# Top-4 selection finished by GpSimd during the attention, eight buffers in the projections, and rows of maxima turned in the score banks

**Trace summary.** How to read it: one execution, slowest core, us unless ns; L and a number is a source line. 1 busy time by engine, 2 the same in 40 slices (tenths; PEclk the granted TensorE clock), 3 DMA queues, 4 the chain that set the end, 5 groups by cost and what they waited for, 6 DMA issues and landing times. The chain is left out here.

```text
span 1315.9 us, 28105 instructions
## 1 busy us (share of the span) xinstructions
PE 1192.4 (91%) x8402; PEld 594.6 (45%) x8403; DVE 1006.0 (76%) x1539; ACT 752.2 (57%) x1568; POOL 537.8 (41%) x827
## 2 busy tenths in 40 slices
PE   5987856996889999999999999999899999997998
PEld 2543422332233333333333333333478788784665
DVE  5576778895679999999999999996155555554888
ACT  4543520484568888888888888888633333331000
POOL 6875753445532313233232322311167666672000
PEclk9987985697789999999999999999999999998999
DMA  6455533265423332343323333230377676663775
GB/s 217 154 152 193 170 102 102 97 233 184 102 79 108 89 98 75 85 109 88 100 68 94 101 92 91 77 86 27 108 220 232 207 214 197 201 188 134 230 234 169
DMA packets 119320, 181.22 MB, mean 138 GB/s; under 512 B 32449, under 2 KB 80961, under 8 KB 117314
## 3 DMA queue, kind: packets, MB, share of 16 engines
q1 hardware_dynamic: 103874, 138.03, 36.0%
q0 software_dynamic: 15360, 42.04, 9.4%
HBM read 99.18 MB, written 80.29 MB: 136 GB/s over the span
## 5 line engine op out<-in xcount | busy, mean ns | idle before, releaser
L1025 DVE TENSOR_REDUCE mx<-pm 128x1 f32<-128x1024 f32 x512 | 623.2, 1225 | 53.8 <-PE pm L1075 53.3
L999 ACT ACTIVATE pr<-pst 128x512 f32<-128x512 f32 x1024 | 556.5, 596 | 162.6 <-PE pst L1092 115.4
L1075 PE MATMUL pm<-kt,qt 48*128 48x512 f32 x1024 | 392.7, 468 | 21.4 <-DVE mx L1025 21.4
L1092 PE MATMUL pst<-qt,kt 50*128 50x512 f32 x1024 | 384.9, 456 | 0.0
L1104 PE MATMUL po<-pr,vt 128*17 128x256 f32 x4096 | 328.4, 393 | 10.0 <-ACT osb L1009 9.6
L1075 PEld LDWEIGHTS pm<-kt,qt 48*128 48x128 f32 x1024 | 159.3, 196 | 246.7 <-DVE mx L1025 169.3
L1257 POOL DMA_INDIRECT s_y<-ys_c,slot_c x144 | 140.1, 973 | 84.9 <-issue 46.9
L1104 PEld LDWEIGHTS po<-pr,vt 128*17 128x17 f32 x4096 | 69.2, 96 | 202.9 <-issue 126.2
L1092 PEld LDWEIGHTS pst<-qt,kt 50*128 50x128 f32 x1024 | 155.9, 190 | 11.0 <-ACT pr L999 10.3
L916 POOL CAST mp<-mx 128x16 fp32r<-128x16 f32 x32 | 6.3, 197 | 356.7 <-DVE mx L1025 356.4
L1334 PE MATMUL c_pG<-w13s,xt_c 128*128 x576 | 149.3, 382 | 0.1
(11 more groups left out here) (191 smaller groups left out, 1207.0 us busy)
## 6 DMA issues: line engine op xcount, KB each, us to landing
xg<-s_xg SPq DMA_DIRECT2D x144, 128.5 KB
yg<-s_y SPq DMA_DIRECT2D x32, 512.0 KB, 3.8
s_q<-stg SPq DMA_DIRECT2D x32, 256.0 KB
s_k<-stg SPq DMA_DIRECT2D x32, 256.0 KB
kt<-s_k SPq DMA_DIRECT2D x32, 256.0 KB
qt<-s_q SPq DMA_DIRECT2D x64, 128.0 KB
s_o<-osb SPq DMA_DIRECT2D x32, 256.0 KB, 5.2
w13s<-w SPq DMA_DIRECT2D x1, 4608.0 KB
```

The costliest lines, as they stand in the source:

```text
L999: nc.scalar.activation(pr[:, (k % 2) * 4 + ORDER[i], :], pst[bank(gg, k, i)][:, :], ACT.Exp, scale=SCALE).then_inc(exp_ok, 1)
L1025: nc.vector.tensor_reduce(mx[:, half, col:col + 1], pm[slot][:, :, :].rearrange("p a n -> p (a n)"), AX.X, ALU.max).then_inc(mx_free, 1)
L1075: mm = pe.matmul(pm[slot][:, kk, :], qt[buf][rows, half, pair, qi * P:(qi + 1) * P], kt[buf][rows, pair, kk * 512:(kk + 1) * 512], start=T ...
L1092: pe.matmul(pst[bank(buf, k, i)][:, :], kt[buf][rows, pair, kc * P:(kc + 1) * P], qt[buf][rows, half, pair, :], start=True, stop=True)\
```

**Old kernel.**

| what | value |
|---|---|
| median (lowest to highest) of 3 runs | 1314.46 us (1314.2 to 1324.44) |
| the profiled execution, and its span | 1318.26 us, 1315.9 us |
| busy PE / DVE / ACT / POOL | 1192.4 / 1006.0 / 752.2 / 537.8 us |
| stage A, stage B, stages C and D (from the timeline) | 0 to 206, 206 to 948, 948 to 1316 us |
| maxima (L1025 DVE TENSOR_REDUCE mx<-pm) | 512 of 1225 ns, idle before them 53.8 us |
| exponentials (L999 ACT ACTIVATE pr<-pst) | 1024 of 596 ns, idle before them 162.6 us |

**Task.**

```python
def reference(x, W_qkv, b_qkv, W_out, b_out, w_gate, w1_e, w3_e, w2_e, w1_s, w3_s, w2_s):
    # x [4, 1024, 256]; 16 heads of 16; 16 experts in 4 groups, F = 128, 2 shared
    xn = _layernorm(x)
    return x + _L0_attn_ref(xn, W_qkv, b_qkv, W_out, b_out) + _L0_ffn_ref(xn, w_gate, ...)

def _L0_attn_ref(x, ...):                       # q, k rotated (RoPE)
    attn = softmax(einsum('bhqd,bhkd->bhqk', q, k) * scale)
    out = einsum('bhqk,bhkd->bhqd', attn, v)
    return out.transpose(0, 2, 1, 3).reshape(B, T, C) @ W_out + b_out

def _gate(x, w_gate):                           # T = 4096 tokens, E = 16, G = 4
    scores = sigmoid(x @ w_gate.T)
    sv = scores.reshape(T, G, E // G)
    group_scores = top_k(sv, 2)[0].sum(-1)
    top_groups = top_k(group_scores, 2)[1]
    masked = where(allowed[:, :, None], sv, -inf).reshape(T, E)
    _, idx = top_k(masked, 4)
    w = take_along_axis(scores, idx, axis=1)
    return w / (w.sum(-1, keepdims=True) + 1e-06), idx

def _L0_ffn_ref(x, ...):
    weights, idx = _gate(x, w_gate)
    combine = (one_hot(idx, E) * weights[..., None]).sum(1)
    g = silu(einsum('th,efh->tef', x, w1_e)); u = einsum('th,efh->tef', x, w3_e)
    routed = einsum('tef,ehf,te->th', g * u, w2_e, combine)
    return routed + _swiglu(x, w1_s, w3_s, w2_s)
```

**Modification.** The routing on VectorE ends with the test against the fourth largest score; the tests, the scores and the counts of all batches are kept (`over`, `tied`, `sc`, `room`). The rest of it (which ties are taken, the number of each choice, the weights) runs on GpSimd in stage B, once for all 32 tiles. The buffers of `vst`, `xn` and `xt` go from 2, 4 and 4 to 8 each. Rows of maxima are turned into a `pst` bank instead of a `pm` bank, as entries of the same ring, and copied out by ScalarE instead of VectorE. The planning on GpSimd is dealt out over five half groups and the sending of tiles starts in the second pair of groups, two tiles to a half group until it has caught up.

```diff
-        vst = sb("vst", [P, 2, H, VW])
-        xn = sb("xn_a", [P, 4, C])
-        xt = sb("xt_a", [P, 4, CC, P])
+        vst = sb("vst", [P, TPB, H, VW])
+        xn = sb("xn_a", [P, TPB, C])
+        xt = sb("xt_a", [P, TPB, CC, P])
...
-                need(act, v_out[t % 2], (b * TPB // 2 + t // 2) * 16)
-                nc.scalar.activation(vst[:, t % 2, :, 0:D],
+                need(act, v_out[t], b * 16)
+                nc.scalar.activation(vst[:, t, :, 0:D],
...
-                for piece in {3: (0, 1), 4: (2, 3), 5: (4, 5), 6: (6,), 7: (7,)}.get(t, ()):
-                    route(nc, dve, own, gb, keep, b, piece, ex_ok, ex_used, sel_ok, passed_dve)
+                if t >= 3:
+                    route(nc, dve, own, gb, keep, b, t - 3, ex_ok, ex_used, passed_dve)
...
-ROOT_LINKS, ROUTE_LINKS = 6, 42
+ROOT_LINKS, ROUTE_LINKS = 6, 22
...
     if piece == 4:
         fourth = bc(gb["top"][:, :, TOPK - 1:TOPK], [P, TPB, E])
-        tt(gb["a"][:, :, PAD:], gb["ms"][:], fourth, ALU.is_gt)
-        tt(gb["bq"][:, :, PAD:], gb["ms"][:], fourth, ALU.is_equal)
-        own.link(v.tensor_reduce(gb["cnt"][:], gb["a"][:, :, PAD:], AX.X, ALU.add))
-        own.link(v.tensor_scalar(gb["cnt"][:], gb["cnt"][:], -1.0, float(TOPK), ALU.mult, ALU.add))
-    if piece == 5:
-        running_count(v, own, gb, "bq")
...
-    if piece == 6:
-        running_count(v, own, gb, "a")
...
-    if piece == 7:
...
+        over = keep["over"][:, rows, PAD:]
+        tt(over, gb["ms"][:], fourth, ALU.is_gt)
+        tt(keep["tied"][:, rows, PAD:], gb["ms"][:], fourth, ALU.is_equal)
+        own.link(v.tensor_reduce(keep["room"][:, rows], over, AX.X, ALU.add))
+        own.link(v.tensor_copy(keep["sc"][:, rows, :], sc))
+
+def running_count(g, own, bufs, src):
+    for sh, dst in ((1, "ca"), (2, "cb"), (4, "ca"), (8, "rank")):
+        to = bufs[dst][:] if dst == "rank" else bufs[dst][:, :, PAD:]
+        own.link(g.tensor_tensor(to, src[:, :, PAD:], src[:, :, PAD - sh:PAD - sh + E], ALU.add))
+        src = bufs[dst]
+
+def choose(nc, own, plan, keep, sel_ok):
+    g, over, tied, rank = nc.gpsimd, keep["over"], keep["tied"], plan["rank"]
...
+    running_count(g, own, plan, tied)
+    own.link(g.tensor_tensor(rank[:], rank[:], keep["room"][:].unsqueeze(2).to_broadcast([P, NT, E]), ALU.subtract))
+    own.link(g.tensor_scalar(flat(rank), flat(rank), 0.0, 0.0, ALU.is_le, ALU.add))
+    own.link(g.tensor_tensor(rank[:], rank[:], tied[:, :, PAD:], ALU.mult))
+    own.link(g.tensor_tensor(over[:, :, PAD:], over[:, :, PAD:], rank[:], ALU.add))
+    g.tensor_copy(keep["sel"][:], over[:, :, PAD:]).then_inc(sel_ok, 1)
+
+def number_choices(nc, own, plan, keep, ws_ok):
+    g, over, rank, mk = nc.gpsimd, keep["over"], plan["rank"], keep["mk"]
+    running_count(g, own, plan, over)
+    for n in range(TOPK):
+        own.link(g.tensor_scalar(mk[:, :, n, :], rank[:], n + 1.0, 0.0, ALU.is_equal, ALU.add))
+    own.link(g.tensor_tensor(mk[:], mk[:], over[:, :, PAD:].unsqueeze(2).to_broadcast([P, NT, TOPK, E]), ALU.mult))
+    own.link(g.tensor_tensor(keep["sc"][:], keep["sc"][:], over[:, :, PAD:], ALU.mult))
+    own.link(g.tensor_copy(rank[:], keep["sc"][:]))
+    halve(nc, own, rank[:], E)
+    g.tensor_scalar(plan["ws"][:], rank[:, :, 0], 1.0, 1e-6, ALU.mult, ALU.add).then_inc(ws_ok, 1)
+
+def weigh_choices(nc, own, plan, keep, rws_ok):
+    g, shape = nc.gpsimd, [P, NT, TOPK, E]
+    own.link(g.tensor_tensor(plan["prod"][:], keep["mk"][:], keep["sc"][:].unsqueeze(2).to_broadcast(shape), ALU.mult))
+    halve(nc, own, plan["prod"][:], E)
...
 # stage B, GpSimd
-            plan_counters(nc, planned, plan, counters_ok)
-            wait_alone(pool, keep_ok, 2, passed)
-            plan_totals(nc, planned, plan, keep, tot_ok)
+            choose(nc, planned, plan, keep, sel_ok)
+            wait_alone(pool, sel_ok, 1, passed)
...
             split(0, 0, 15)
-            plan_offsets(nc, planned, plan, nt_ok, sums_ok)
-            plan_pads(nc, planned, plan, keep, pads_ok, inside_ok)
+            number_choices(nc, planned, plan, keep, ws_ok)
+            plan_counters(nc, planned, plan, counters_ok)
...
+            def planning(i):
+                if i == 0:
+                    wait_alone(pool, keep_ok, 2, passed)
+                    plan_totals(nc, planned, plan, keep, tot_ok)
+                if i == 1:
+                    plan_offsets(nc, planned, plan, nt_ok, sums_ok)
+                    plan_pads(nc, planned, plan, keep, pads_ok, inside_ok)
+                if i == 2:
+                    plan_places(nc, planned, plan, keep)
+                if i >= 3:
+                    send_pads(i - 3)
...
-                        if isinstance(j, int) and j == 0:
-                            tiles = [(n, n % 2, n // 2) for n in range(3 * i - 6, 3 * i - 3) if i > 1]
+                        if isinstance(j, int) and j < 3:
+                            tiles = [(n, n % 2, n // 2) for n in range(8 * j - 10 + 2 * i, 8 * j - 8 + 2 * i) if n >= 0]
...
                         if half or not final(g):
                             split(2 * g + 2 - half, half, place(g, SWITCH - 1 if half else SWITCH + 7, 1))
-                        if isinstance(j, int) and j == 0 and i < 2:
-                            if i == 0:
-                                wait_alone(pool, keep_ok, 2, passed)
-                                plan_places(nc, planned, plan, keep)
-                            else:
-                                send_pads()
+                        if isinstance(j, int) and 4 * j + i < 5:
+                            planning(4 * j + i)
+                        if isinstance(j, int) and j == NG // 2 - 1 and i == 2:
+                            weigh_choices(nc, planned, plan, keep, rws_ok)
...
 # stage B, ScalarE
+            def take_rows(at, slot, half, sent):
+                act.wait_ge(st_ok, at + 1)
+                need(act, mrow_in[half], 32 * sent)
+                nc.scalar.activation(mrow[:, half, :], pst[slot][0:16 * PARTS, 0:P], ACT.Copy).then_inc(exp_ok, 1)
...
 # stage B, VectorE
-            def maxrows(use, slot, half, sent):
-                dve.wait_ge(mx_full, use + 1)
-                need(dve, mrow_in[half], 32 * sent)
-                nc.vector.tensor_copy(mrow[:, half, :], pm[slot][0:16 * PARTS, 0, 0:P]).then_inc(mx_free, 1)
...
-                if use == FIRST_ROWS - 3:
-                    dve.wait_ge(tot_ok, 1)
-                    plan_counts(nc, planned, plan, keep, counters_ok, nt_ok)
...
+                        if isinstance(g, int) and g == 0 and k == 13:
+                            dve.wait_ge(tot_ok, 1)
+                            plan_counts(nc, planned, plan, keep, counters_ok, nt_ok)
...
 # stage B, TensorE
-            def turn_rows(slot, use, half, n):
-                need(pe, mx_free, use - 1)
+            def turn_rows(slot, at, half, n):
+                need(pe, exp_ok, at - 2)
                 pe.wait_ge(mp_ok, n + 1)
-                pe.matmul(pm[slot][0:16 * PARTS, 0, 0:P], mp[:, half, :, :, :].rearrange("p u a c -> p (u a c)").bitcast(F32),
-                          ident[:], start=True, stop=True).then_inc(mx_full, 1)
+                pe.matmul(pst[slot][0:16 * PARTS, 0:P], mp[:, half, :, :, :].rearrange("p u a c -> p (u a c)").bitcast(F32),
+                          ident[:], start=True, stop=True).then_inc(st_ok, 1)
...
-            pe.matmul(pst[2][:, :], keep["ones"][:], sel, start=True, stop=True)
-            pe.matmul(po[:, :], keep["below"][:], sel, start=True, stop=True).then_inc(pre_ok, 1)
             pe.wait_ge(qk_in[0], LOAD)
...
+                if use == AHEAD - 2:
+                    pe.wait_ge(sel_ok, 1)
+                    pe.matmul(pst[2][:, :], keep["ones"][:], sel, start=True, stop=True)
+                    pe.matmul(po[:, :], keep["below"][:], sel, start=True, stop=True).then_inc(pre_ok, 1)
```

More of the change, by code:

```diff
@@ L234, in first_loads @@
                         sp.wait_ge(st_out[i], STORES * 16)
-                        sp.wait_ge(v_out[i], TPB // 2 * 16)
+                    for i in range(TPB):
+                        sp.wait_ge(v_out[i], 16)
                     load_keys(sp, s_k, first["kt"][0], 0, first["qk_in"])
@@ L334, in _ @@
             own.link(v.memset(gb["lt4"][:], 0.0))
-            for n in ("bq", "a", "c", "ex2"):
-                own.link(v.memset(gb[n][:, :, 0:PAD], 0.0))
+            for n in ("over", "tied"):
+                own.link(v.memset(keep[n][:, :, 0:PAD], 0.0))
             for g in range(1, G):
                 own.link(v.memset(gb["lt4"][:, g, 0:g], 1.0))
-            for n in range(TOPK):
-                own.link(v.memset(gb["kth"][:, n:n + 1], n + 1.0))
             dve.wait_ge(c_in, 16)
@@ new lines, in route @@
+        own.link(v.tensor_copy(keep["sc"][:, rows, :], sc))
[6 more added lines that the diff above has]
+    g, over, tied, rank = nc.gpsimd, keep["over"], keep["tied"], plan["rank"]
+    flat = lambda a: a[:].rearrange("p n e -> p (n e)")
```

(136 more changed lines are left out.)

134 lines of the change are left out of this document (57 added, 77 removed).

**Forecast.** It took VectorE to bound the steady state, with ScalarE and TensorE close behind. Projections 28, start of the attention 25 and steady state 18 sum to 71 us; 67 kept, so 1,247 us, range 1,220 to 1,282.

**Effect.** Faster: a run takes 5.8% less time than it did.

The median is 1240.8 us (1238.1 to 1242.9) against 1316.1 us before; the ratio is 0.942 with a 95% interval of 0.940 to 0.944. The profiled execution of after took 1243.98 us, 3 us above the median; its span is 1241.3 us.

What follows compares the result with a forecast made beforehand.

Steps and rivals of the forecast that it cites:

- The three stretches: Projections with their end, 28 us; start of the attention, 25 us; steady state, 18 us; sum 71 us, of which 67 kept.
- the second price: Start of the attention: 22 of 29 us lost, plus 3 us for plan_counts and the first row copy leaving VectorE.
- The projections: Waits for vst stores and stg: 20 of 41 us; last batch's uncovered routing tail: 8.0 us; together 28 us.
- the 41 us: Projections: ScalarE's 27.9 us wait for vst stores and TensorE's 13.3 us wait for stg, partly overlapping; 20 us taken.
- The start of the attention: 300 to 450 us: GpSimd's pads and tiles precede splits TensorE needs; 22 of 29 us, plus 3 for work leaving VectorE.
- The steady state: VectorE bounds groups at 41.3 us; turning rows in score banks returns 1.2 of 2.0 us a group, 18 us over 15.
- The way to the other side: New GpSimd chains, some 33 us before the second split, delay first turns, TensorE's clock drops; ends near 1,332 us.

**Why the prediction was right, and where it was off.**

The forecast was 1247 us with 1220 to 1282; measured were 1240.8 us. The gain of 75 us has four parts; three are shown by a run with that part alone done or undone. Dealing out GpSimd's planning is the largest: alone in the kernel before it gave 33 us (1284.2 us; 27.7 to 38.9 us less). The shorter routing on VectorE gave about 21 us; no run had it alone, and it is read from the start of the attention with and without it (207.1 and 185.7 us with few buffers, 196.8 and 175.9 us with eight), which the rest of the change hardly moves (205.9 us with the planning alone dealt out, 176.3 us with only the rows put back). Turning the rows in the score banks gave 18 us (1258.0 us with that part alone put back; the interval is about 6 us either way). The eight buffers gave 10 us of that start in the trace; by the times they gave 8.7 us (4.7 to 12.6) done alone, and 8.6 us were lost with them undone in the kernel after (1249.4 us). Together these are 82 us; about 7 us are given back, and where is in the last point. The three stretches that I had priced at 28, 25 and 18 us thus gave 31, 33 and 18. That the total came within 6 us of the forecast is partly luck: the second price was 8 us too small, and the loss that the sum left out was nearly as large.

**The projections: 28 us forecast, 31.2 us measured; the reason was half right.** I added two waits, ScalarE's 27.9 us for the stores of vst and TensorE's 13.3 us for VectorE's stg, took half of the 41 us, and added the routing's uncovered 8.0 us at the end. The sum came out near, but with other shares. The first wait was worth far less than its length. With eight buffers alone the vst wait vanished, the start moved by 10.3 us, and 10.8 us appeared as a wait for stg: the sync engine issues all stores in order, and what it is late with stopped ScalarE at whichever buffer came up next. The longest of these waits (9.1 us twice before, 12.4 us after) follow the loads of the attention's first keys and queries, which stand between the stores in that queue; no run moved them. With short routing and few buffers the wait for vst even grew to 41.7 us while the stage became 21 us shorter. So the lengths of these waits were no price list. The second wait was worth about its whole length: of the routing's 21 us, 8 are the tail and 0.9 two matmuls of counts that moved behind the start; the other 12 or so lie beside the projections, and with the routing short, TensorE's wait of 13.3 us for stg is no longer among the waits. That half of the 41 us was about right for both together was luck. Beside the projections the routing's small instructions on VectorE stretched next to GpSimd's rotations. The running count before, from 60 to 180 us and then after 188 us when GpSimd was idle (minimum/median/maximum ns):

```profile
L579 DVE TENSOR_TENSOR g_ex<-g_c x6: 292/699/1361, 69.4 to 171.1; 128x128 f32<-128x128 f32 x6
```

```profile
L579 DVE TENSOR_TENSOR g_ex<-g_c x2: 291/292/294, 198.0 to 200.4; 128x128 f32<-128x128 f32 x2
```

The same instruction takes 0.29 us alone and up to 1.36 us beside GpSimd, whose additions there take 1.26 us. The Trainium skill's page "SBUF — State Buffer", section "SBUF: two separate sides", says that a VectorE instruction with two inputs from SBUF and a GpSimd instruction that reads SBUF exclude each other for a whole instruction; the trace agrees: 1.36 us at the longest is 0.29 us and a wait shorter than one such addition. That this stretching made the 12 us is not shown: the part of the routing that left takes 8.0 us for a batch with GpSimd idle, 24 us for the three batches that run beside the projections, so its mere length would do as well, and no run told the two apart.

**The start of the attention: 22 us taken of 29, and 3 us for work leaving VectorE; 33 us came with the planning dealt out.** The mechanism was right: GpSimd sent all pads ahead of one split that TensorE needed and three tiles ahead of each of the next two, and with smaller portions TensorE never waits for it. The size was off. I counted 29 us from the matmuls that did not pass between 300 and 450 us and then took three quarters, for safety. All of it returned: from 300 to 450 us 1416 matmuls pass with the planning dealt out and 1126 before, which at 9.36 per us is 31 us. Ahead of 300 us came about 3 us more, as I had put down for work leaving VectorE, though in that run only `plan_counts` left it and the first row copy stayed. The stands themselves were 19.1 us (three, the longest 10.6 us); most of the rest is the granted clock, 0.50 after them, where 5 us held 32 matmuls instead of 48. By an estimate from such short stretches (310 to 320, 340 to 355 and 370 to 380 us, where 244 matmuls passed and 336 would have at 48 in 5 us) the low clock cost some 10 us.

**The steady state: 18 us forecast, 17.8 us measured (about 6 us either way).** A group of 32 maxima took 41.2 us with the rows in VectorE's ring and 40.0 us with the rows in the score banks. VectorE bounds it in both: a maximum takes 1225 ns, 32 of them 39.2 us. Of the 2.0 us that a group wasted the change returned 1.2 us, as forecast.

**The way to the other side happened, but small.** I named GpSimd's new chains ahead of the second split, some 33 us by my count, as what could hold up the first turns and drop the clock. They do. The chains took 13 us ahead of the first split and, with the planning's counters, 26 us between the two; TensorE then waits 2.9 us from 222 us on for the second, and the granted clock is low until 240 us in the profiled execution of the kernel after.

```profile
PE pst L1112 <- POOL mp L938: 2.9, 1, 2.9
```

```profile
220.00:225.00 5.00, 2.43 (x24) 0.78 (x24) 3.06 (x3) 2.50 (x5) 2.81 (x13) 1.00 0.00 0
225.00:230.00 5.00, 4.67 (x28) 1.74 (x30) 2.45 (x2) 2.44 (x5) 4.13 (x7) 0.63 0.37 79
230.00:235.00 5.00, 5.00 (x32) 1.45 (x32) 2.51 (x3) 2.58 (x5) 3.88 (x7) 0.50 0.98 412
235.00:240.00 5.00, 5.00 (x32) 1.30 (x24) 3.18 (x3) 2.84 (x6) 0.19 (x1) 0.50 0.97 417
```

At the 9.65 matmuls per us of its steady state 193 would pass in these 20 us; 116 did, which is 8 us lost. That is about what is missing in the sum of the parts: the attention would be 735.0 less 33.1 less 18 us, 684 us, and takes 691.

The chains alone do not make this loss. With the rows turned in `pm` again and all else as in the kernel after, the same chains run at the same time (the split ends at 225.5 us, in the kernel after at 225.2). But TensorE comes to the turn later there and waits only 1.1 us, the clock stays up, and in the same 20 us 190 matmuls pass:

```profile
PE pm L1108 <- POOL mp L929: 1.1, 1, 1.1
```

```profile
220.00:225.00 5.00, 4.50 (x48) 1.43 (x44) 4.71 (x5) 4.34 (x8) 2.99 (x13) 1.00 0.00 0
225.00:230.00 5.00, 4.35 (x42) 1.73 (x42) 3.76 (x5) 3.17 (x6) 3.94 (x8) 1.00 0.29 63
230.00:235.00 5.00, 5.00 (x52) 1.72 (x48) 5.00 (x5) 4.43 (x9) 3.88 (x7) 1.00 0.97 406
235.00:240.00 5.00, 4.69 (x48) 1.71 (x48) 4.63 (x5) 4.50 (x9) 0.54 (x1) 1.00 1.00 424
```

So the chains, the earlier turn and the fall of the clock make it together. That this is the 7 us given back fits the rows; a run with the chains shortened was not made.

**What to carry to other kernels.**

Price a hold-up by the work that did not pass (matmuls per us against the steady rate), not by the wait alone: here 19 us of waiting went with 31 us of lost matmuls, and some 10 us of the difference is the clock that fell behind each stand. Deal out work of a helper engine so that each portion ends before the small step that the bounding engine needs of it. Where one queue issues all stores in order, look at what stands in that queue before making a buffer deeper: here the wait moved from one buffer to the next (27.9 us for vst became 10.8 us for stg), and a run was needed to tell that 10 us were won.

**What the runs showed of the hardware that was not expected.**

The same stand cost different amounts through the clock in two executions. With few buffers put back into the kernel after, the same split made TensorE wait 3.0 us, and the granted clock was back at 1.00 five us later, not fifteen:

```profile
230.00:235.00 5.00, 2.13 (x24) 0.56 (x20) 2.77 (x3) 2.21 (x5) 2.98 (x14) 1.00 0.00 0
235.00:240.00 5.00, 4.88 (x34) 1.60 (x36) 2.45 (x2) 2.53 (x6) 4.13 (x6) 0.66 0.41 97
240.00:245.00 5.00, 5.00 (x54) 1.82 (x56) 4.93 (x5) 4.47 (x9) 3.88 (x7) 1.00 0.95 406
245.00:250.00 5.00, 4.69 (x48) 1.62 (x40) 4.62 (x4) 4.52 (x9) 0.01 (x1) 1.00 1.03 435
```

In these 20 us 160 matmuls pass, where 116 did. Its attention took 686.7 us, 4.3 us less than that of the kernel after in its profiled execution, with the same instructions in it. What made the clock come back sooner is not shown.

On GpSimd an instruction with two constants (a comparison, then the addition of 0) was slower than one that adds two tensors. In the kernel after (175 to 225 us; busy us, mean ns), over 512 elements:

```profile
L577 POOL TENSOR_SCALAR mk<-p_rank 128x512 f32<-128x512 f32 x4 | 7.7, 1924 | 0.8 <-POOL mk L577 0.6 <-POOL p_rank L553 0.2
...
L553 POOL TENSOR_TENSOR p_rank<-p_ca 128x512 f32<-128x512 f32 x2 | 2.5, 1260 | 0.4 <-POOL p_ca L553 0.4
...
L566 POOL TENSOR_SCALAR p_rank<-p_rank 128x512 f32<-128x512 f32 x1 | 1.9, 1940 | 0.2 <-POOL p_rank L565 0.2
```

Five such comparisons make 9.6 us of the chains that stand ahead of the second split.
